# One loop over all 16 rounds of an embedding tower, without a round's lag between transposes and fields

### Which function is being tuned?

```python
e = jnp.stack([tbl_f[ids[:, f]] for f in range(26)], axis=1)      # 512 x 26 x 64
x = layer_norm(dense_t @ Wd.T, gd, bd)                            # 512 x 128
y = layer_norm(jnp.einsum('bnd,ed->bne', e, Ws), gs, bs)          # 26 fields to 128
y = jnp.einsum('bne,pn->bep', y, Wsi)                             # 26 fields to 32
y = jnp.swapaxes(layer_norm(y, gsi, bsi), 1, 2)
T = jnp.concatenate([x[:, None, :], y], axis=1)                   # 33 x 128 per sample
Z = jnp.einsum('bnd,bmd->bnm', T, T)                              # gram of each sample
z = layer_norm(Z[:, TRIL_I, TRIL_J] @ Wl.T, gl, bl)[:, :384]
h = jnp.concatenate([z, dense_t], axis=1)
h = jnp.maximum(h @ W_top1 + b_top1, 0.0)                         # 512 units
h = jnp.maximum(h @ W_top2 + b_top2, 0.0)                         # 256 units
return h @ W_top3                                                 # 512 x 1
```

### What does the change do?

The loop takes all 16 rounds on the three engines. In a round, transposes, e_gram, fields and project of the same q follow one another, and the norm of round q - 1 lies in round q. The moves of the tile before stand ahead of e_gram in its second round, interact is split over the second and third, turn_z stands in the fourth ahead of fields and hidden1 behind project, and hidden2 and its ReLU move to the first round of the tile after. The reciprocal of the second norm becomes a function of its own (norm_recip). The result is taken in three parts instead of two, in banks p_gr, p_o and p_tr, and the output's DMA waits for three. No operation on the data is added or left out.

```diff
@@ -167,7 +167,7 @@
         p_y = ctx.enter_context(nc.psum_tensor("p_y", [P, 2, 512], F32))
         last_o, last_t, last_z = p_tr, p_eg, p_gr
         last_h1 = [p_y[:, 0, :], p_y[:, 1, :]]
-        first_y, last_y = p_o, p_tr
+        first_y, middle_y, last_y = p_gr, p_o, p_tr
         dense_banks = [p_u[0][:, :], p_u[1][:, :], p_y[:, 0, :], p_y[:, 1, :]]
 
         ids_in, ws_in, wsi_in, x_in, w1_in, bias_in, wl_in, mlp_in = (
...
@@ -514,68 +514,51 @@
             x_product()
             dense_hidden(0)
             dense_hidden(1)
-            transposes(0)
-            dense_hidden(2)
-            e_gram(0)
-            x_turn()
-            dense_hidden(3)
-            for q in range(ROUNDS - 3):
+            for q in range(ROUNDS):
                 k, c = divmod(q, CHUNKS)
-                transposes(q + 1)
+                transposes(q)
+                if q == 0:
+                    dense_hidden(2)
+                if k >= 1 and c == 1:
+                    move_x(k - 1, p_gr, MOVE_X, ALL_GROUPS)
+                    move_main(k - 1, p_o, ALL_GROUPS)
+                elif q >= 2:
+                    if q == 2:
+                        pe.wait_ge(items_one, 1)
+                    sample_gram(q - 2)
+                e_gram(q)
+                if q == 0:
+                    x_turn()
+                    dense_hidden(3)
+                if q in (1, 2):
+                    extra_weights(Z_PARTS[q - 1])
+                if k >= 2 and c == 0:
+                    hidden2(k - 2)
+                if k >= 1 and c == 1:
+                    interact(k - 1, range(0, 2))
+                if k >= 1 and c == 2:
+                    interact(k - 1, range(3, KX))
+                if k >= 1 and c == 3:
+                    turn_z(k - 1)
                 if q == 0:
                     pe.wait_ge(wt_ready, 1)
                     pe.wait_ge(d1_ready, 2)
                 fields(q)
-                e_gram(q + 1)
-                if k >= 1:
-                    if c == 0:
-                        sample_gram(q - 1)
-                    if c == 1:
-                        interact(k - 1, range(0, 2))
-                    if c == 2:
-                        turn_z(k - 1)
+                if k >= 1 and c == 1:
+                    interact(k - 1, range(2, 3))
                 if q == 0:
                     pe.wait_ge(bias_ready, 1)
                     pe.wait_ge(d1_ready, HID1 // P)
                 project(q)
-                if q == 1:
-                    pe.wait_ge(items_one, 1)
-                if q >= 1 and (k == 0 or c > 0):
-                    sample_gram(q - 1)
                 if q == 0:
                     x_sum()
-                if q in (1, 2):
-                    extra_weights(Z_PARTS[q - 1])
-                if k >= 1:
-                    if c == 0:
-                        move_x(k - 1, p_gr, MOVE_X, ALL_GROUPS)
-                        move_main(k - 1, p_o, ALL_GROUPS)
-                    if c == 1:
-                        interact(k - 1, range(2, KX))
-                    if c == 2:
-                        pe.wait_ge(mlp_in, 32)
-                        hidden1(k - 1)
-                    if c == 3:
-                        hidden2(k - 1)
+                if k >= 1 and c == 0:
+                    sample_gram(q - 1)
+                if 1 <= k < LAST and c == 3:
+                    pe.wait_ge(mlp_in, 32)
+                    hidden1(k - 1)
 
             q, k = ROUNDS - 1, LAST
-            transposes(q - 1)
-            fields(q - 2)
-            interact(k - 1, range(0, 1))
-            e_gram(q - 1)
-            project(q - 2)
-            sample_gram(q - 3)
-            interact(k - 1, range(1, 3))
-            fields(q - 1)
-            interact(k - 1, range(3, 4))
-            transposes(q)
-            interact(k - 1, range(4, KX))
-            e_gram(q)
-            project(q - 1)
-            sample_gram(q - 2)
-            fields(q)
-            turn_z(k - 1)
-            project(q)
             hidden1(k - 1, units=UNIT_HALVES[0], signal=False)
             sample_gram(q - 1)
             hidden1(k - 1, units=UNIT_HALVES[1])
@@ -586,14 +569,17 @@
             pe.wait_ge(x_moved, k + 1)
             move_x(k, p_u[0], KX * move_size(EARLY), LATE)
             move_main(k, p_u[1], LATE)
+            pe.wait_ge(h2_ready, k - 1)
+            result(first_y, slice(0, (k - 1) * P))
             interact(k, range(KX), last_o)
             hidden2(k - 1)
+            pe.wait_ge(y_ready, 1)
             turn_z(k, (last_t,) * (KEPT // P - 1) + (last_z,))
+            pe.wait_ge(h2_ready, k)
+            result(middle_y, slice((k - 1) * P, k * P))
             for units, bank_ in zip(UNIT_HALVES, last_h1):
                 hidden1(k, bank_, units, onto_dense=True)
             last_hidden2(k)
-            pe.wait_ge(h2_ready, k)
-            result(first_y, slice(0, k * P))
             pe.wait_ge(h2_ready, k + 1)
             result(last_y, slice(k * P, BATCH))
 
@@ -727,10 +713,13 @@
                 dve.tensor_reduce(ss2[:, h, :], sq[:, h, :].rearrange("p (b j) -> p b j", j=PROJ),
                                   AX_X, ALU.add).then_inc(ss2_done, 1)
 
+            def norm_recip(q):
+
+                dve.wait_ge(sd2_done, q + 1)
+                dve.reciprocal(rs2[:, :, :], sd2[:, :, :]).then_inc(rs2_done, 1)
+
             def norm_scale(q):
                 c = q % CHUNKS
-                dve.wait_ge(sd2_done, q + 1)
-                dve.reciprocal(rs2[:, :, :], sd2[:, :, :]).then_inc(rs2_done, 1)
                 wait(dve, gr_done, q - CHUNKS + 1)
                 dve.wait_ge(rs2_done, q + 1)
                 for h in range(2):
@@ -787,41 +776,33 @@
             bias_first()
             bias_second()
             x_norm()
-            rows_sum(0)
-            rows_scale(0)
-            for q in range(ROUNDS - 3):
+            for q in range(ROUNDS):
                 k, c = divmod(q, CHUNKS)
-                rows_sum(q + 1)
-                if k >= 1 and c == 0:
+                if k >= 1 and c == 1:
                     merge(k - 1)
-                norm_sum(q, 0)
-                rows_scale(q + 1)
-                norm_sum(q, 1)
-                norm_scale(q)
+                if k >= 1 and c == 3:
+                    out_scale(k - 1)
+                if k >= 2 and c == 0:
+                    add_dense(k - 2)
+                if q >= 1:
+                    norm_sum(q - 1, 0)
+                    norm_sum(q - 1, 1)
+                rows_sum(q)
+                if q >= 1:
+                    norm_recip(q - 1)
+                rows_scale(q)
+                if q >= 1:
+                    norm_scale(q - 1)
                 if q == 0:
                     mixing()
-                if k >= 1 and c == 1:
+                if k >= 1 and c == 2:
                     out_stats(k - 1)
-                    out_scale(k - 1)
-                if k >= 1 and c == 2:
-                    add_dense(k - 1)
 
             q, k = ROUNDS - 1, LAST
-            rows_sum(q - 1)
-            norm_sum(q - 2, 0)
-            rows_scale(q - 1)
-            norm_sum(q - 2, 1)
-            norm_scale(q - 2)
-            out_stats(k - 1)
-            rows_sum(q)
-            rows_scale(q)
-            out_scale(k - 1)
-            norm_sum(q - 1, 0)
-            norm_sum(q - 1, 1)
-            norm_scale(q - 1)
             norm_sum(q, 0)
             norm_sum(q, 1)
             merge(k, EARLY)
+            norm_recip(q)
             norm_scale(q)
             add_dense(k - 1)
             merge(k, LATE)
@@ -977,77 +958,60 @@
             act.wait_ge(x_agg, 1)
             root(x_sd[:, :], x_mv[:, :, 1], 1.0).then_inc(x_root, 1)
             dense_bias(1)
...
+            for q in range(ROUNDS):
                 k, c = divmod(q, CHUNKS)
...
+                if k >= 1 and c == 1:
+                    copy_gram(q - 2)
+                if q >= 1:
+                    squares(q - 1, 0)
+                copy_et(q)
                 if q == 0:
+                    dense_bias(2)
+                if q >= 1:
+                    squares(q - 1, 1)
+                if q == 1:
                     act.wait_ge(xt_ready, 1)
                     act.wait_ge(zx_clear, 1)
...
+                if q >= 1:
+                    place_x(q - 1)
+                if k >= 1 and c == 1:
                     place_main(k - 1, p_o, ALL_GROUPS)
                     place_x_rows(k - 1, p_gr, MOVE_X, ALL_GROUPS, 1)
...
+                elif q >= 2:
+                    copy_gram(q - 2)
+                if k >= 2 and c == 0:
+                    relu1(k - 2)
+                if q >= 1:
+                    norm_roots(q - 1)
+                row_root(q)
+                if q == 0:
+                    act.wait_ge(pe_xt, 1)
+                    act.activation(x_t[:, :], p_gr[:, :], ACT.Identity, bias=gdb[:, 1:2],
+                                   scale=gdb[:, 0:1]).then_inc(xt_ready, 1)
+                    dense_bias(3)
+                copy_u(q)
```

(50 more changed lines are left out.)

### What does the profiler show before the change?

How to read it: one execution, slowest core, us unless ns; L and a number is a source line. 1 busy time by engine, 2 the same in 40 slices (tenths; PEclk the granted TensorE clock), 3 DMA queues, 4 the chain that set the end, 5 groups by cost and what they waited for, 6 DMA issues and landing times.

```text
span 173.2 us, 4788 instructions
## 1 busy us (share of the span) xinstructions
PE 142.0 (82%) x1985; PEld 106.8 (62%) x1985; DVE 106.7 (62%) x235; ACT 77.5 (45%) x189; POOL 103.4 (60%) x114
## 2 busy tenths in 40 slices
PE   1791898699939396979999599699988998989694
PEld 1650467366538385547988365698966666764591
DVE  3798234688733678476778746767786678750400
ACT  3021235535473556418555634374655446540223
POOL 5787777777777777777777777777777400000000
PEclk9998589999987999999999999999999999999999
DMA  5701651281111111111111111111111100000000
GB/s 178 241 8 29 174 204 25 48 313 26 34 25 30 27 34 23 33 24 30 27 29 27 27 30 27 30 25 36 23 29 32 23 4 0 4 4 0 0 4 0
DMA packets 4951, 8.15 MB, mean 47 GB/s; under 512 B 2105, under 2 KB 2617, under 8 KB 4802
## 3 DMA queue, kind: packets, MB, share of 16 engines
q0 software_dynamic: 3328, 3.41, 10.3%
q1 hardware_dynamic: 1298, 3.99, 6.5%
q10 hardware_dynamic: 304, 0.45, 0.8%
HBM read 7.84 MB, written 0.00 MB: 45 GB/s over the span
## 4 chain that ended last, share of the span: by engine, by line
POOL 54%; issue 18%; PE 15%; DVE 5%; DMA 3%; ACT 2%; POOLq 1%; ACTq 0%; DVEq 0%
POOL e L277 54%; PE p_o L400 3%; PE p_tr L400 3%; PE p_y L421 2%; DMA rows_in<-in_rows_in 2%; DMA e<-in_table,index 1%; PE p_gr L385 1%; PE p_u L345 1%; ACT h L934 1%; PE p_u L450 1%; PE p_o L421 1%; DVE o_stats L761 1%; PE p_o L457 1%; DVE z L770 1%; POOLq L67 1%
## 5 line engine op out<-in xcount | busy, mean ns | idle before, releaser
L277 POOL DMA_INDIRECT e<-in_table,index x104 | 101.1, 972 | 32.6 <-issue 31.4
L727 DVE TENSOR_REDUCE ss<-sq 128x16 f32<-128x512 f32 x32 | 21.6, 682 | 14.1 <-ACT sq L865 12.4
L293 PE MATMUL p_tr<-setup,e 128*128 128x128 f32 x52 | 9.5, 301 | 16.3 <-DMA e<-in_table,index 16.3
L345 PE MATMUL p_u<-wt,e 128*128 128x192 f32 (+4 forms) x128 | 21.3, 311 | 1.4 <-DVE e L721 1.4
L345 PEld LDWEIGHTS p_u<-wt,e 128*128 128x128 f32 x128 | 19.9, 197 | 2.2 <-DVE e L721 1.4
L707 DVE TENSOR_TENSOR prod<-e,p_eg 128x384 f32<-128x384 f32 (+1 forms) x16 | 9.4, 585 | 18.1 <-PE p_eg L330 17.8
L293 PEld LDWEIGHTS p_tr<-setup,e 128*128 128x128 f32 x52 | 6.5, 151 | 22.5 <-DMA e<-in_table,index 15.3
L737 DVE TENSOR_TENSOR items<-p_y,rs 128x512 f32<-128x512 f32 x30 | 19.3, 686 | 1.3
L330 PE MATMUL p_eg<-gram_w,e_t 128*128 128x128 f32 x104 | 15.8, 293 | 3.4 <-ACT e_t L849 3.4
L330 PEld LDWEIGHTS p_eg<-gram_w,e_t 128*128 128x128 f32 x104 | 14.2, 204 | 6.3 <-ACT e_t L849 4.8
L865 ACT ACTIVATE sq<-p_y 128x512 f32<-128x512 f32 x30 | 16.1, 589 | 3.8 <-PE p_y L369 3.8
(11 more groups left out here) (148 smaller groups left out, 203.0 us busy)
## 6 DMA issues: line engine op xcount, KB each, us to landing
e<-in_table,index POOLq DMA_INDIRECT x104, 2.5
wl<-in_wl SPq DMA_DIRECT2D x1, 1280.0 KB
w<-in_w SPq DMA_DIRECT2D x1, 768.0 KB
dense_wd<-in_dense_wd SPq DMA_DIRECT2D x1, 641.0 KB, 4.8
w_w<-in_w_w SPq DMA_DIRECT2D x1, 513.0 KB
w_dense<-in_w_dense SPq DMA_DIRECT2D x1, 512.0 KB, 5.7
wsi_touch<-in_wsi_touch ACTq DMA_DIRECT2D x1, 247.0 KB, 5.0
setup<-in_setup ACTq DMA_DIRECT2D x1, 160.5 KB, 2.9
```

The source lines that it names most:

```text
L277: pool.indirect_dma_start(e[:, t, :], None, a["table"], bass.IndirectOffsetOnAxis(ap=index[:, t:t + 1], axis=0),).then_inc(first_rows if t ...
L293: last = pe.transpose(p_tr[:, i * P:(i + 1) * P], e[:, lo + 2 * i:lo + 2 * i + 2, :].rearrange("p h d -> p (h d)"), ident[:, :])
L345: last = pe.matmul(p_u[bk % 2][:, (b0 - bk * CB) * PROJ:(b1_ + 1 - bk * CB) * PROJ], e[:, at:at + 2, :].rearrange("p h d -> p (h d)"), wt[ ...
L727: dve.tensor_reduce(ss2[:, h, :], sq[:, h, :].rearrange("p (b j) -> p b j", j=PROJ), AX_X, ALU.add).then_inc(ss2_done, 1)
```

### What were the times without the change?

| What | Before |
|---|---|
| Median of 3 runs | 175.65 us (174.22 to 176.01) |
| Profiled execution, time | 175.36 us |
| Profiled execution, span | 173.2 us |
| TensorE busy | 142.0 us (82%) |
| GpSimd (gathers) busy | 103.4 us (60%) |
| VectorE busy | 106.7 us (62%) |
| ScalarE busy | 77.5 us (45%) |
| Granted TensorE clock, mean | 0.97 |
| Chain that ended last | 54% gathers of GpSimd, 18% issue, 15% TensorE |

### Faster or slower?

The kernel now needs 14.2% more time.

The changed kernel took 200.87 us (median of 4 runs, 199.14 to 203.88) against 175.72 us: the ratio is 1.1418, with a 95% interval of 1.1279 to 1.1557, or 25 us more. The ratio leaves out the profiled execution, which at 203.88 us was the slowest of the four.

What follows compares the result with a forecast made beforehand. Gathers set the pace at 32.2 us a tile, TensorE close behind; without the lag a tile takes 36 to 37 us. About 11 us of backlog, less 1.7 us already late and 1 us at the end, gave plus 8: 183.5 us, range 173 to 189.

Steps and rivals of the forecast that it cites:

- work at full clock: TensorE's matmul work per tile: about 30.7 us, from 23.65 of 25 us busy at full clock.
- the waits of a tile: TensorE's unfilled waits over a tile's rounds: 6 us beside 30.7 us of work, so 36 to 37 us.
- the start of the backlog: Delay behind the gathers, counted over tiles 1 to 3 up to the last transposes, growing to about 11 us.
- The wait of fields: In each round, from the end of e_gram to the start of fields, 2.8 us pass, no longer overlapped.
- 11 us of backlog: TensorE's lag behind the gathers at the last transposes, built up over tiles 1 to 3: about 11 us.
- the fill-ins: Work inside a round's waits: two interact columns of 0.9 us each, or hidden2 in their place.
- the faster rival: Whole kernel: waits filled better than counted, time 172.5 us; chance 0.20 of faster by over 1%.
- The price set on the lag alone: All rounds: removing the one-round lag between transposes and fields removes the overlap that kept TensorE fed; sum plus 8 us.
- What was to come off: End of the kernel: the result split over three banks takes about 1 us off.
- The 1.7 us for last transposes: Before the change, the last transposes ran 1.7 us after their data landed; set against the 11 us of backlog.
- The other side: All rounds: waits better filled, rounds keep to the gathers, last transposes start at 138.1; faster by over 1% at 0.20.

Runs made afterwards that it cites:

- the second norm's order alone: The changed kernel, without the lag, with the second norm of round q - 1 finished ahead of the first norm of round q: 231.26 us, ratio 1.3192.

### Why was the prediction right in direction and wrong in size?

The prediction was 183.5 us, with a range of 173 to 189, and slower at 0.73. Slower was right; 200.87 us lies above the range, 17.4 us over the forecast.

The main cause of the 25 us is that fields (the step of TensorE that mixes the 26 fields) now waits in each round for the first norm of its own round, while the whole second norm of the round before lies in the same stretch, between one project and the next. TensorE stood idle for 20.9 us ahead of fields, 1.4 us before. With fields reading the rows unscaled, so that it need not wait for the first norm, and nothing else edited, the kernel took 184.21 us, 15.6 us less by the ratios. With the lag between transposes and fields put back, and the second norm finished ahead of the next rows' first norm, it took 183.95 us, and fields and project together stood idle for 1.4 us until VectorE's results. Both gains hold a part of what the half clock, below, costs: the granted clock was 0.972 and 0.953 in these two kernels, 0.914 in the changed one.

Three terms of the prediction's sum failed: work at full clock (about 6 us), the waits of a tile (5.7 us over tiles 1 to 3) and the start of the backlog (5.4 us). Together that is about 17 us, an estimate from the ratios and from the kernel that ran at full clock.

**The wait of fields, right.** The prediction took 2.8 us from the end of e_gram (the matmuls of the first norm) to the start of fields from a round of the kernel before, where other work covered all but 0.8 us, and said that it would now stand open. In the changed kernel it is 2.8 us as well in the fourth round of tile 2, and TensorE is idle for 2.5 us of it.

**The sum at full clock, wrong.** The prediction counted TensorE's work at the clock of one stretch of the kernel before ("busy 23.65 of 25 us at full clock") and put what waits do to the clock at nothing. Behind waits of 2.3 to 3.2 us the granted clock fell to 0.50, and fields took 2.18 us for 1.19. With unused matmuls in those waits the clock was 0.99, and the kernel took 193.94 us: the half clock costs about 6 us. The trace of the kernel before could have warned: behind a wait of 3.2 us for a gather, its clock was 0.51 from 52 to 54 us. The Trainium skill, page "TensorE: Matmul & The Clock Gate", section "HAM oscillation — how this bites in real kernels", says that a loop in which TensorE waits in pass after pass keeps falling back to the half clock (in its example the waits are for a DMA, and about 3 to 5 us long); the trace agrees that the clock falls back again and again, with 0.50 from 52 to 58 us and 0.98 from 58 to 60, but here behind shorter waits too, down to 2.3 us.

**The waits of a tile, too small.** The prediction had 6 us of waits beside 30.7 us of work, 36 to 37 us a tile. With the unused matmuls in the waits, at full clock, tiles 1 and 2 took 39.0 and 38.5 us. TensorE was busy for 34.1 and 33.3 us of them, of which 4.6 and 1.9 us went to the unused matmuls: the work was about 29.5 and 31.5 us, near the 30.7, and what was left, idle or filled, was 9.5 and 7.0 us. From the first transposes of tile 1 to the last transposes that kernel took 104.4 us, 5.7 us more than the prediction's sum gives (from 50.4 us to 138.1 plus its 11 us of backlog). One reason lies in the fill-ins: the prediction put hidden2 into the first round of a tile, but the new order has none there in tile 1, and in the changed kernel its fields waited 3.2 us. Two small sums of the prediction are off and decide nothing: 23.65 of 25 us is 30.5 us of a tile's 32.2, and the faster rival's time would be about 173.0 us, not 172.5.

**The start of the backlog, too late.** The prediction let it begin with tile 1, at the data's arrival. Before, tile 1 opened at 50.4 us, after a wait for its data; with the lag and the second norm's order put back, at 50.5 us, on their arrival. In the changed kernel it opened at 56.7 us, and at full clock at 55.9 us: the four rounds of tile 0 already ran more than 5 us behind. In the changed kernel TensorE waited 0.9, 0.9 and 2.7 us ahead of fields in three of them.

**The price set on the lag alone, incomplete.** The prediction named the one-round lag as what kept TensorE fed. With the lag put back by itself the kernel took 207.04 us: fields did not wait, but TensorE stood idle for 24.4 us ahead of project, because project writes the bank that the second norm reads, and that norm's scaling was queued behind the first norm of the next rows. The kernel before had both: fields a round late, and the second norm finished within its own round.

**What was to come off, there only at full clock.** The prediction took 1 us off the end for the result in three parts. From the start of the last transposes to the end the changed kernel takes 33.3 us, 33.4 before. The last interact started 17.2 us behind the last transposes, 16.4 before, and from there to the end it took 16.1 us, 17.0 before: the 0.9 us came, and as much was lost ahead of it. At full clock, with the unused matmuls, the two stretches are 16.0 and 16.1 us, so the half clock took it. The 1.7 us for last transposes that had been late already is only where the backlog is counted from, and no run speaks against it.

**The other side.** The strongest case against, that other work would cover the waits and the gathers keep the pace, did not occur: the transposes waited for a gather once, 3.1 us at the start.

What the new places of the MLP steps cost by themselves stays open. All that is left beside the two norms' order is 9 us (183.95 against 174.7 us), and that includes the end of the loop and an order of ScalarE made for the experiment.

### What carries over to other kernels?

When a loop's stages are pulled into one pass, list for each engine what lies between two uses of the same single buffer, here the bank p_y: every chain in that stretch is now in series, and an order that puts one chain ahead of the other only swaps the wait. Take an overlap away, or put it back, as a whole, buffers and orders of all engines included; here half of it cost 7 us (the lag put back alone) or 31 us (the second norm's order alone) more than none. And price waits of an engine whose clock follows its activity twice, as idle time and as slower work behind it.

### What did the runs show of the hardware?

Added matmuls made a kernel faster. With TensorE idle for 2.68 us ahead of fields in the fourth round of tile 0, the granted clock fell to 0.50, and the six matmul instructions of fields took 2.18 us; with four instructions of unused matmuls in that gap the clock stayed at 1.00, and the six took 1.19 us. In all, the time fell from 200.87 to 193.94 us. The clock does not follow the length of one gap alone: in the changed kernel it also fell at about 85.4 us, behind a gap of 1.04 us ahead of fields and a smaller one, while the kernel with the unused matmuls had a gap of 1.06 us ahead of fields at 119.61 us and a granted clock of 1.00 from 118 to 124 us.
